# Expert routing batch by batch: folded centroids, and gathering tiles in place of a scatter

**Profile.** The page is one execution under the profiler, slowest core; times in us unless marked ns, Lnnn a source line. Parts: engine busy times, 40 slices in busy tenths (PEclk is TensorE's granted clock), DMA queues, the critical chain, the costliest instruction groups (busy, mean ns, idle before and its releaser), DMA issues. The chain is left out here.

```text
span 733.4 us, 14478 instructions
## 1 busy us (share of the span) xinstructions
PE 561.1 (77%) x5309; PEld 478.7 (65%) x5309; DVE 392.4 (53%) x1176; ACT 359.8 (49%) x832; POOL 131.3 (18%) x189
## 2 busy tenths in 40 slices
PE   4799999998358008999999972469999999717743
PEld 3677887877237008999998962468788888515642
DVE  3667666666321701243323244457767677568775
ACT  2788778876120003323232312268888888645420
POOL 1132433341200260000000017202222222100000
PEclk9999999999756557999999995589999999958778
DMA  6211111110298256545454402401111110000001
GB/s 162 98 46 64 66 65 45 44 44 1 61 359 265 76 196 209 197 162 197 163 195 165 145 29 81 163 1 44 42 45 43 43 45 4 2 1 0 1 0 50
DMA packets 38200, 66.33 MB, mean 90 GB/s; under 512 B 4626, under 2 KB 29299, under 8 KB 38004
## 3 DMA queue, kind: packets, MB, share of 16 engines
q1 hardware_dynamic: 35444, 55.59, 23.1%
q0 software_dynamic: 2688, 9.83, 4.2%
HBM read 51.00 MB, written 14.42 MB: 89 GB/s over the span
## 5 line engine op out<-in xcount | busy, mean ns | idle before, releaser
L824 PE MATMUL a_ring<-ident,a_e 112*125 112x112 f32 x768 | 101.6, 283 | 4.2 <-ACT a_e L445 4.0
L824 PEld LDWEIGHTS a_ring<-ident,a_e 112*125 112x125 f32 x768 | 90.1, 191 | 21.4 <-issue 13.1
L1155 ACT ACTIVATE ex_h_t<-ex_h,b_e 128x128 f32<-128x128 f32 x168 | 47.9, 368 | 96.9 <-PE ex_h L1407 96.9
L453 ACT ACTIVATE a_et<-a_ring 125x448 f32<-125x448 f32 x128 | 62.8, 542 | 48.3 <-PE a_ring L824 48.3
L610 DVE CUSTOM_DVE_ANT_0 a_e<-a_s,a_mask 112x375 f32<-112x375 f32 x128 | 65.3, 543 | 31.5 <-issue 18.2
L1407 PE MATMUL ex_h<-ex_xg_t,w_s 128*128 128x128 f32 x672 | 80.9, 280 | 0.1
L1407 PEld LDWEIGHTS ex_h<-ex_xg_t,w_s 128*128 128x128 f32 x672 | 79.1, 197 | 0.5 <-DVE ex_xg_t L1302 0.5
L603 DVE TENSOR_REDUCE a_mx<-a_s 112x2 f32<-112x750 f32 x64 | 59.7, 933 | 35.7 <-PE a_s L815 35.7
L1419 PE MATMUL ex_y<-w_s,ex_h_t 128*128 128x256 f32 x336 | 75.8, 379 | 0.0
L445 ACT ACTIVATE a_e<-a_e,a_shift 112x375 f32<-112x375 f32 x128 | 69.1, 599 | 3.9 <-DVE a_shift L615 2.8
L1419 PEld LDWEIGHTS ex_y<-w_s,ex_h_t 128*128 128x128 f32 x336 | 62.3, 190 | 7.6
(11 more groups left out here) (254 smaller groups left out, 815.2 us busy)
## 6 DMA issues: line engine op xcount, KB each, us to landing
w_s<-in_L_ffn_W SPq DMA_DIRECT2D x21, 1024.0 KB, 5.0
w_all<-in_L_ffn_W SPq DMA_DIRECT2D x8, 1024.0 KB, 12.0
ct_dram<-a_ct SPq DMA_DIRECT2D x8, 752.0 KB, 4.4
a_ct<-ct_dram POOLq DMA_DIRECT2D x8, 752.0 KB
a_ctx<-in_ctx SPq DMA_DIRECT2D x8, 375.0 KB
x_slots<-ex_zeros SPq DMA_DIRECT2D x1, 2688.0 KB
ex_xg<-x_slots SPq DMA_DIRECT2D x21, 128.0 KB, 4.8
y_slots<-ex_y_sb SPq DMA_DIRECT2D x21, 128.0 KB, 1.7
```

The source lines that it names most:

```text
L453: a.activation(et[:, t % 2, kc], bank("et", t, kc)[0:KP, 0:4 * S], ACT.Copy)\
L824: last = nc.tensor.transpose(bank("et", t, kc)[0:KP, r * S:(r + 1) * S], es[:, t % 2, r, kc * KP:(kc + 1) * KP], ident[0:S, 0:S])
L1155: last = a.activation(h_t[:, i % 2, f], hb[i % 2][:, f * 128:(f + 1) * 128], ACT.Gelu, bias=b1_e[:, i % 2, f:f + 1])
```

**Timings so far.**

| | us |
|---|---|
| median of 3 runs (739.17 to 745.89) | 740.35 |
| profiled execution, its own time | 735.44 |
| its span | 733.4 |
| TensorE busy | 561.1 (77%) |
| VectorE busy | 392.4 (53%) |
| ScalarE busy | 359.8 (49%) |
| GpSimd busy | 131.3 (18%) |
| TensorE busy from 240 to 260, and from 260 to 280 | 1.29, 3.09 |
| TensorE busy from 280 to 380, of 100 | 99.78 |

**Computes.**

```python
def ffn_ref(x, centroids, Wp, bp, W1, b1, W2, b2):   # x: layernorm of the residual
    x_hyper = project_to_ball(x @ Wp + bp)
    c_proj = project_to_ball(centroids)
    x_norm_sq = clip(sum(x_hyper * x_hyper), None, 0.99)
    c_norm_sq = clip(sum(c_proj * c_proj), None, 0.99)
    dot = einsum('bnd,ed->bne', x_hyper, c_proj)
    diff_sq = maximum(x_norm_sq[..., None] + c_norm_sq - 2.0 * dot, 0.0)
    denom = (1.0 - x_norm_sq)[..., None] * (1.0 - c_norm_sq) + EPS
    dist = arccosh(clip(1.0 + 2.0 * diff_sq / denom, 1.0 + EPS, None))
    top_v, top_i = top_k(-dist, 2)
    comb = sum(one_hot(top_i, E) * softmax(top_v)[..., None], axis=2)
    h = gelu(einsum('bnd,edf->bnef', x, W1) + b1)
    return einsum('bne,bned->bnd', comb, einsum('bnef,efd->bned', h, W2) + b2)
```

**Patch.** The small loads (Wp, bp, centroids, b1) move into the first attention layer. Normalization, transposes and projection go batch by batch; the products of the centroids with Wp and bp are appended to these as 8 more columns, so that one product of 264 columns gives the projection and the dots; ScalarE sums the squares. Powers on GpSimd stand in for roots on ScalarE. The normalized rows are stored in order (xn_rows). The token of each slot is found by sums of products of one-hot matrices (place in the tile against tile, times row and batch offset), and each tile gathers its own rows by an indirect transfer. The zeroing, the scatter and the tile loads of x_slots are gone. The first three W1 loads go to ScalarE's queue, the shares are computed behind the tiles.

```diff
-    x_slots = nc.dram_tensor("x_slots", (NT * 128, D), F32)
+    xn_rows = nc.dram_tensor("xn_rows", (T, D), F32)
...
+                            sp.dma_start(wp_x[:, :, 0:D], w_p.rearrange("(c p) n -> p c n", p=128)).then_inc(small_in, 16)
+                            sp.dma_start(bp_x[:, 0:D], b_p.rearrange("(o n) -> o n", o=1).broadcast_to([S, D]))\
+                                .then_inc(small_in, 16)
+                            sp.dma_start(cen[:], centroids).then_inc(small_in, 16)
+                            sp.dma_start(b1_nat[:], b_1.rearrange("e (c p) -> (e c) p", p=128)).then_inc(small_in, 16)
...
-                        n = 16
-                        sp.dma_start(wp_sb[:], w_p.rearrange("(c p) n -> p c n", p=128)).then_inc(small_in, n)
-                        sp.dma_start(bp_sb[:], b_p.rearrange("(c p) -> p c", p=128),
-                                     allow_slow_non_contiguous=True).then_inc(small_in, n)
-                        sp.dma_start(cen[:], centroids).then_inc(small_in, n)
-                        sp.dma_start(b1_nat[:], b_1.rearrange("e (c p) -> (e c) p", p=128)).then_inc(small_in, n)
-                        sp.dma_start(b2_all[:], b_2.rearrange("(o e) d -> o e d", o=1)
-                                     .broadcast_to([128, E, D])).then_inc(small_in, n)
-                        sp.wait_ge(zero_out, 1)
-                        sp.dma_start(x_slots.rearrange("(c p) d -> p c d", p=128),
-                                     zeros[:].rearrange("p (o d) -> p o d", o=1).broadcast_to([128, NT, D]))\
-                            .then_inc(zero_in, 16)
                         for e in range(E):
                             sp.dma_start(w2_all[:, e].rearrange("p (c d) -> p c d", c=FC),
                                          w_2[e].rearrange("(c p) d -> p c d", p=128)).then_inc(w2_in, 16)
+                        sp.dma_start(b2_all[:], b_2.rearrange("(o e) d -> o e d", o=1)
+                                     .broadcast_to([128, E, D])).then_inc(b2_in, 16)
 
                         def load_w1(i):
                             at = sp.value_load(expert[0:1, i:i + 1], min_val=0, max_val=E - 1)
                             sp.dma_start(w1_s[:, i % 3], w_1[bass.ds(at, 1)].rearrange("o (c p) f -> p (o c) f", p=128))\
                                 .then_inc(w1_in[i % 3], 16)
 
-                        def load_x(i):
-                            sp.dma_start(xg[:, i % 3], x_slots[i * 128:(i + 1) * 128]).then_inc(xg_in[i % 3], 16)
-
                         sp.wait_ge(expert_out, 1)
-                        for i in range(3):
-                            load_w1(i)
-                        sp.wait_ge(scattered, 16 * 2 * B)
-                        for i in range(3):
-                            load_x(i)
-                        sp.dma_start(wu[:], w_up.rearrange("(c p) k -> p c k", p=128)).then_inc(ffn_in, 16)
-                        sp.dma_start(wd[:], w_down.rearrange("(c p) k -> p c k", p=128)).then_inc(ffn_in, 16)
+                        sp.dma_start(wu, w_up.rearrange("(c p) k -> p c k", p=128)).then_inc(ffn_in, 16)
+                        sp.dma_start(wd, w_down.rearrange("(c p) k -> p c k", p=128)).then_inc(ffn_in, 16)
...
-                                sp.wait_ge(xg_ps, i + 1)
-                                load_x(i + 3)
...
+                        def deviation(b):
+                            pool.wait_ge(mv_out, b + 1)
+                            g.tensor_scalar(var[:, b:b + 1], mv[:, b, 1:2], LN_EPS, None, ALU.add).then_inc(var_out, 1)
+                            pool.wait_ge(var_out, b + 1)
+                            g.tensor_tensor(rstd[:, b:b + 1], var[:, b:b + 1], power[:, 0, 0:1], ALU.pow).then_inc(rstd_out, 1)
...
+                        for i in range(NT):
+                            if i >= 3:
+                                pool.wait_ge(xg_ps, i - 2)
+                            g.indirect_dma_start(out=xg[:, i % 3], out_offset=None, in_=xn_rows[:],
+                                                 in_offset=bass.IndirectOffsetOnAxis(ap=source[:, i:i + 1], axis=0))\
+                                .then_inc(xg_in[i % 3], 16)
+                            if i == 2:
+                                pool.wait_ge(pair_ready, 1)
+                                g.tensor_tensor(root2[:].rearrange("p j b -> p (j b)"), prod2[:].rearrange("p j b -> p (j b)"),
+                                                power[:, 1], ALU.pow).then_inc(root2_ready, 1)
...
-                                g.indirect_dma_start(
-                                    out=x_slots[:], out_offset=bass.IndirectOffsetOnAxis(ap=slot[:, j, b:b + 1], axis=0),
-                                    in_=xn[:, b], in_offset=None).then_inc(scattered, 16)
...
+                        def squares(b):
+                            act.wait_ge(y_out, b + 1)
+                            if b:
+                                act.wait_ge(nsq_out, b)
+                            a.activation(y_junk, yx[:, b, 0:D], ACT.Square, accum_out=nsq[:, b:b + 1]).then_inc(nsq_out, 1)
...
+                        for b in range(B + 2):
+                            if b < B:
+                                v.bn_stats(stats[:, b], x_sb[:, b]).then_inc(stats_out, 1)
+                            if 1 <= b <= B:
+                                dve.wait_ge(stats_out, b)
+                                v.bn_aggr(mv[:, b - 1], stats[:, b - 1]).then_inc(mv_out, 1)
+                            if b >= 2:
+                                dve.wait_ge(rstd_out, b - 1)
+                                v.tensor_scalar(xn[:, b - 2], x_sb[:, b - 2], mv[:, b - 2, 0:1], rstd[:, b - 2:b - 1],
+                                                ALU.subtract, ALU.mult).then_inc(xn_out, 1)
...
+                            v.tensor_tensor(yx[:, b], yb[b % 2][0:S, 0:D + E], bp_x[:], ALU.add).then_inc(y_out, 1)
...
+                        slots = slot_f[:].rearrange("p j b -> p (j b)")
+                        link(v.tensor_scalar(tile_f[:], slots, 1.0 / 128, -127.0 / 256, ALU.mult, ALU.add))
+                        link(v.tensor_scalar(tile_f[:], tile_f[:], NR, NR, ALU.add, ALU.subtract))
+                        link(v.scalar_tensor_tensor(place_f[:], tile_f[:], -128.0, slots, ALU.mult, ALU.add))
+                        link(v.tensor_tensor(in_tile, tile_of, tile_f[:].rearrange("p (n o) -> p n o", o=1)
+                                             .broadcast_to([S, 2 * B, NT + 1]), ALU.is_equal))
+                        v.tensor_scalar(token_in[:, :, 0], in_tile, real["row_no"][:], None, ALU.mult).then_inc(place_out, 1)
+                        v.tensor_tensor(token_in[:, :, 1], in_tile, row_of, ALU.mult).then_inc(place_out, 1)
+                        for n in range(2 * B):
+                            v.tensor_scalar(at_place[:, n], real["place_no"][:], place_f[:, n:n + 1], None, ALU.is_equal)\
+                                .then_inc(place_out, 1)
...
+                        v.tensor_copy(source[:], tb[0][:, 0:NT]).then_inc(source_out, 1)
...
+                        def projected(b):
+                            pe.wait_ge(xt_out, b + 1)
+                            if b >= 2:
+                                pe.wait_ge(y_out, b - 1)
                             for k in range(DC):
-                                last = nc.tensor.matmul(wide4[n][:, 0:HALF], wp_sb[:, k, m * 128:(m + 1) * 128],
-                                                        xft[:, k, cols], start=k == 0, stop=k == DC - 1)
+                                last = nc.tensor.matmul(yb[b % 2][0:S, 0:D + E], xnt[:, b % 4, k], wp_x[:, k], start=k == 0,
+                                                        stop=k == 1)
...
+                            for m in range(DC):
+                                nc.tensor.matmul(tb[1][:, k * E:(k + 1) * E], wp_t[:, m, k * 128:(k + 1) * 128], cen_t[:, m],
+                                                 start=m == 0, stop=m == 1)
...
-                                nc.tensor.matmul(yb[0][0:S, 16 * b:16 * b + E], yt[:, k, cols], cen_t[:, k],
-                                                 start=k == 0, stop=k == 1)
-                            for k in range(DC):
-                                last = nc.tensor.matmul(yb[0][0:S, 16 * b + E:16 * b + E + 1], ysq[:, k, cols],
-                                                        ones[:, 0:1], start=k == 0, stop=k == 1)
...
+                        for n in range(2 * B):
+                            pe.wait_ge(place_out, n + 3)
+                            for part in range(2):
+                                last = nc.tensor.matmul(tb[0][:, 0:NT + 1], at_place[:, n], token_in[:, n, part],
+                                                        start=n + part == 0, stop=n + part == 2 * B)
+                        last.then_inc(source_ps, 1)
```

(73 more changed lines are left out.)

321 lines of the change are left out of this document (154 added, 167 removed).

**Forecast.** The prediction took the serial head to add directly to the time and TensorE to bound the tiles. Four head stretches summed to 49 us against 82.9, about 34 saved, giving 706 us, 697 to 714 in 8 cases of 10.

**Effect.** Faster: a run takes 5.0% less time than it did.

| | us |
|---|---|
| before, median of 4 | 740.68 (739.17 to 745.89) |
| changed, median of 4 | 704.48 (700.95 to 706.32) |
| ratio | 0.9497, 95% interval 0.9444 to 0.9551 |

The kernel is 36 us faster, at 704.48 us; the forecast was 706. The profiled execution of the changed kernel took 706.32 us, its span is 704.6.

What follows compares the result with a forecast made beforehand.

Steps and rivals of the forecast that it cites:

- The head is serial, so what is cut from it comes off the end: Expert phase, first normalization to first expert product: 82.9 us with no expert tile running, a serial chain; cuts shorten the kernel.
- Start to projection: Head up to the projection: 17.9 us falls to 8.5, with small loads a layer earlier and normalization and transposes batch by batch.
- Projection to routing: Projection, squares and distance products: 25.3 us falls to about 14, since folding removes the distance products; 16 products take about 10.3.
- Routing with the search for the tokens: Routing arithmetic: 13.6 us loses about a microsecond but gains masks, sixteen place compares and 32 small products: about 19.5 us.
- Scatter, reload and transposes: End of head: 26.1 us shrinks to about 7: 1.2 us on GpSimd, a landing (6.7 for the first scatter), and the turn.
- The sum: The four changed stretches of the head total 49 us against 82.9, about 34 saved.
- The tiles stay bound by TensorE: The 21 tiles behind the head stay bound by TensorE; later gathers run three tiles ahead.
- The shares hide under the gathers of the results: After the tiles: the shares, moved behind them, hide under the gathers of the results.
- Slower only if the gathers on GpSimd fell behind: Per-tile gathers: 2 us lost on each of 21 tiles would give 42 back, ending near 748 us; slower 0.02.

**Why the prediction was right, point by point.**

**The head is serial, so what is cut from it comes off the end.** Right, and the main cause of the outcome. The expert phase's head, from the first statistics of its normalization to the first expert product, fell from 82.9 and 83.1 us in two executions to 51.2 in two, 32 of the 36 us between the medians. Of that, 11.1 us came off between the slots and the first product, where a search and a gather took the place of scatter and reload, 10.7 between the first projection and the routing, 7.1 ahead of the projection, and 2.8 in the routing. Single runs show two of these parts: with the gathers alone in the kernel before the head was 12.8 us shorter, with the early loads alone 9.4, with both 19.7. The folding was never run alone.

**Start to projection, 8.5 us forecast for 17.9.** Measured 10.9, 2.4 too few in the forecast. It priced normalization and transposes, but not the fold of the centroids into Wp, for which the first projection now waits: its last product takes squares that GpSimd computes behind the deviations of all eight batches, and begins 9.7 us into the phase. In a version that folds ahead of the transposes and takes these squares' products behind the projections, the first projection starts after 8.3 us. The forecast also took the wait that ended here as one for the small loads. It ended with b2, a load of 1 MB that the change moves away as well; with the small loads alone put back in the changed kernel the head grew by only 3.2 us.

**Projection to routing, 14 us forecast for 25.3.** Measured 14.6, and with the mechanism that was named: the distance and norm products after the projection, 12 us, are gone. In a kernel that had the early loads and the gathers but the old products, this stretch took 22.8 us, since its projections ran at the higher clock; so 8.2 us go with the folding, the squares on ScalarE and the batchwise order together. The power on GpSimd that stands in for a root, 1.68 us, has no term of its own in the forecast and lies in this stretch.

**Routing with the search for the tokens, 19.5 us forecast.** Measured 17.1. The arithmetic and rank products lost 2.8 us by this cut, not one; with the power and its one helper (2.2 us) counted here, as the root that they replace was, it is 0.6. The search takes 5.8 us; with the tokens taken from a fixed list the head was 3.8 us shorter, so most of the search is on the path.

**Scatter, reload and transposes, 26.1 us, to a gather of 7.** Measured 8.75. The terms that the forecast named add up to more than 7: a landing of 6.7 us from the issue and the 1.2 us from the first turn to the product, as in the kernel before, make 7.9. Measured were 6.8 us from the issue to the first turn and 1.9 from there to the product. The landing was under load, as forecast: it takes 5.3 us in the median. With 2 MB of later weights loaded behind the first tile it took 3.5, and the head shrank by 2.1 us; 1.4 of these went again in the first tile, whose products TensorE met at its lower clock. Gathers in place of the scatter, in the kernel before, brought the time from 739.5 to 723.7 us, the larger of the two parts that were run alone.

**The sum, 49 us against 82.9, 34 saved.** Measured 51.2, 32 saved. That it came so near is in part luck: the start and the gather took 2.4 and 1.8 us more than forecast, the routing 2.4 less.

**The tiles stay bound by TensorE, nothing gained there.** This was off by a small term that happened to make up for the 2 us too many in the sum. The tiles took 155.4 and 157.4 us in two executions of the kernel before, 152.6 and 152.7 after. There TensorE did wait now and then: the rows of a tile were queued behind 1 MB of weights a tile ahead and came up to 1 us late, 1.4 and 3.5 us in all; the gathers go out three tiles ahead from GpSimd, and every step behind the second tile is 7.25 us. The other 1.2 to 1.3 us are the first tile, whose first products took 6.17 and 6.03 us before and 4.86 after, at a clock that rose sooner.

**The shares hide under the gathers of the results.** Nearly: from the end of the tiles to the second attention layer it takes 30.4 us in two executions, and took 29.8 and 30.0.

**Slower only if the gathers on GpSimd fell behind.** They don't: behind the second tile the trace has no wait of TensorE for rows.

**What a comparison of only two traces would have missed.** The first profiled execution of the kernel before took 735.4 us, 5 below its median; its attention layers were 4.6 and 3.7 us shorter than in a second trace of 746.6. Between the two first traces the spans differ by only 28.8 us, though head and tiles gained 34.4. Whether the early loads cost the first attention layer a microsecond or two is not shown: with the early loads alone the head was 9.4 us shorter and the time only 6.1.

**What to carry to other kernels.**

Sum a serial head stretch by stretch, and then ask of each stretch what ends it second: the wait for the first loads held the projection for 7 us before, but it ended with a load of 1 MB that the routing didn't need, and putting the small ones back cost only 3. Look at which load of a shared wait lands last. A scatter that must be complete before the first use can often be turned round into a gather for each user; the way from the slots to the first expert product fell from 26.6 to 15.5 us here, 5.8 us of search included, and the rows left a queue in which weights stood ahead of them. Starting TensorE early is worth little while something else that it needs comes late: look for small products whose input stands in a long queue of another engine (a version that folds the centroids earlier, with three smaller steps, took 698.5 us against 706.0). Measure a head to a point behind the first tile: what is won at the first product can go again while TensorE's clock rises.

**What the runs showed that had not been expected.**

- Power on GpSimd is a price on the path: 0.58 us for one column, 1.68 for 8 and 2.95 for 16, at 112 partitions.
- The same 16 projection passes of the kernel before took 8.76 us in one run and 6.28 with the small loads early, by the granted clock alone (0.50 in the first 3 us in the one, 1.00 in the other).
- The time of the untouched stages varies by 8 us between executions (the two attention layers, 4.6 and 3.7 us), which is more than most of the parts measured here; the heads of two executions of a kernel agree within 0.2 us, and so decide where times can't.
